# Four-layer graph network: SyncE issues all stores, one phase's one-hots move to ScalarE, a bias product is halved, rows are turned a slot sooner

## The chip, the core and the metric

One core of a Trainium2 chip. The metric is the device time of one execution of the whole program, in microseconds; lower is better. Before the change it is 4757.09 us (median of 3 runs, 4745.98 to 4758.61).

## The reference

`x` has 100000 nodes of 64 features; 50000 edges (`src`, `dst`, sorted by `dst`) have a type and a weight. Four layers follow each other, each of the form x = x + layer(relu(layernorm(x))):

```
h = relu(layernorm(x)); x = x + sage1(sage0(h))         # sage: relu(h @ W_self + mean_of_neighbours(h) @ W_neigh + b)
h = relu(layernorm(x)); x = x + segment_sum(h[dst], src)              # edges reversed
h = relu(layernorm(x)); x = x + relu(sum_r segment_sum((h[src] @ weight[r]) where type == r, dst) + h @ self_loop_w.T)
h = relu(layernorm(x)); x = x + segment_sum(h[src] * edge_weight[:, None], dst)
```

Every output row depends on gathered rows, so each layer reads its rows by index from HBM and adds them up by destination.

## The kernel before

`load_weights` and `place_edges` come first (some 1130 us): edges are ranked and scattered into tables sorted by destination block, while the first dense layer is made of `x` and written as Y0 and S0. Then five calls of `phase` follow, each over all nodes, with a barrier between them:

- A: sums gathered rows of Y0, averages, adds S0 rows, turns the result, multiplies with the second sage weights, writes Y1 (for neighbours) and S1 (self). `bias` is `b1`, whose neighbour half is zero for every chunk: the row is laid out as 4 x (64 zeros, 64 bias values).
- B: sums gathered rows of Y1, averages, adds S1 and `x`, writes X1.
- C: gathers rows of X1, normalises them on the edge side, adds them to X1, writes X2 and the normalised H4 (`chained`, `norm`).
- D: gathers rows of H4, multiplies by the type's weights in pairs of chunks, adds the product of the node's own H4 rows (turned on TensorE), adds X2, writes X3 (`relational`).
- E: gathers rows of X3, normalises, weights, adds to X3, writes the output (`chained`).

A phase goes in slots, some 208 each. A slot takes one block of 512 nodes (tiles of 128 x 256) or a part of one, and two chunks of 128 gathered edges. For each slot TensorE multiplies one-hot rows (`place`) with spread rows (`spread`) into `ps_sum` (`front`, line 683), and VectorE adds that to the running block (`add_up`, 927). `place` is made either by VectorE in one operation (861) or, in the phases listed in `BY_ACT` (27), by ScalarE in three Abs and one Relu (`placing`, 754).

Each engine runs its own list of stages per slot, given to `steps` (593) as (stage, ahead): in slot n the stage works on slot n + ahead, and within a slot the stages run in the order of the list. Buffers are four deep (`U`), the loop has four slots per turn. Semaphores tie the engines. GpSimd gathers all 392 chunks of a phase on its own, one indirect DMA each (672), and tells in groups of eight; `spreading` (852) waits for a group every four slots.

SyncE fetches rows with `fetch_block` (650): a register load of the block number (652), a wait until the buffer is free, a DMA of 128 KB (654). Stores are made by `store` (625): a register load (628), a wait for the finished tile, one DMA (635) or two in A (632); in C `store_normed` (638) stores two tiles in every other slot. Before the change ScalarE issues the stores of A, B, C and E (lines 816 to 829), as the last stages of its slot, and SyncE those of D.

In A, `product` (715) puts the bias into all 512 columns of `ps_mix` with a product of three bf16 rows (719), then adds two products of 256 columns (721). In D, `turn` (703) turns the own rows 6 slots ahead as the last stage of TensorE's slot; ScalarE copies them out (`evacuate`, 799, also 6 ahead); `front`, 5 ahead, multiplies them (692) at its start.

Of the kernel before, what the change touches and what calls it, by code (L numbers as in the profile page):

```python
# [5 lines left out]
N, D, E, REL = 100000, 64, 50000, 8  # L6
C, K, U = 4, 3, 4
# [16 lines left out]
PC = 16  # L24
NP = NB * BLK // (128 * PC)
FREED = 1024
BY_ACT = ("C", "E",)
FAR = 1.0e6
EPS = 1e-5
ROUND = float(3 << 22)  # L30
# [454 lines left out]
def phase(nc, io, keepers, tag, a, rows_of, h_of, x_of, weights, bias, x_to, h_to,  # L485
          degrees=False, weighted=False, relational=False, sage=False, norm=True, edge_norm=False, chained=False):

    with ExitStack() as ctx:
# [10 lines left out]
        by_act = tag in BY_ACT  # L499
# [13 lines left out]
        if weights:  # L513
            turned = sb(q("turned"), [128, 2, 2, 128])
# [18 lines left out]
        if bias:  # L533
            ps_mix = [ps(q(f"ps_mix{k}"), [128, 512]) for k in range(2)]
# [11 lines left out]
        n_out = 2 if bias else int(x_to is not None) + int(h_to is not None)  # L546
        S = lambda name: [sem(q(f"{name}{u}")) for u in range(U)]
        own_in, x_in, stored, h_stored = S("own_in"), S("x_in"), S("stored"), S("h_stored")
# [65 lines left out]
        def land(eng, sems, per_use, ahead):  # L614

            count = eng.value_load(iters[0:1, 0:1], min_val=NG, max_val=-(-SMAX // U))
            for u in range(U):
                eng.wait_ge(sems[u], (count + (ahead + U - 1 - u) // U) * 16 * per_use)
                eng.sem_inc(taken, 1)
# [5 lines left out]
        def store(eng):  # L625

            def stage(n, u, r):
                b = eng.value_load(ids[0:1, 1, bass.ds(n, 1)], min_val=0, max_val=NB + U - 1)  # L628
                until(eng, added[u] if chained else mixed[u], r + 1)
                if bias:  # L630
                    for k in range(2):
                        eng.dma_start(view(io[h_to[k]])[bass.ds(b, 1), :, :].rearrange("b p w -> (b p) w"), made[:, u, k, :]).then_inc(stored[u], 16)
                for t, src in () if bias else ((x_to, xn), (None if norm else h_to, hn)):
                    if t is not None:
                        eng.dma_start(view(io[t])[bass.ds(b, 1), :, :].rearrange("b p w -> (b p) w"), src[:, u, :]).then_inc(stored[u], 16)  # L635
            return stage
# [11 lines left out]
        @block.sync  # L648
        def _(sp):
            def fetch_block(t, dst, arrived, used, first_only=False):  # L650
                def stage(n, u, r):
                    b = sp.value_load(ids[0:1, 3 if first_only else 0, bass.ds(n, 1)], min_val=0, max_val=NB + U)
                    until(sp, used[u], r)
                    sp.dma_start(dst[:, u, :], view(io[t])[bass.ds(b, 1), :, :].rearrange("b p w -> (b p) w")).then_inc(arrived[u], 16)
                return stage

            own_ahead, x_ahead = lead if relational else 5, 8 if chained else norm_lead + 3
            steps(sp, [*([(fetch_block(h_of, hb, own_in, turn_out if relational else whole, relational), own_ahead)] if own else []),
                       *([(fetch_block(x_of, xb, x_in, summed if chained else mixed, chained), x_ahead)] if x_of else []),
                       *([(store(sp), 0)] if relational else [])])  # L660
            if relational:
                land(sp, stored, n_out, 0)
            if own:
                land(sp, own_in, 1, own_ahead)
            if x_of:
                land(sp, x_in, 1, x_ahead)
# [14 lines left out]
        @block.tensor  # L681
        def _(pe):
            def front(n, u, r):
                until(pe, placed[u], r + 1)
                until(pe, spread_made[u], r + 1)
                v, c = before(u, r, 2)
                until(pe, added[v], c)
                p = ps_sum[u % 2]
                if relational:
                    until(pe, turn_out[u], r + 1)  # L690
                    for j in range(2):
                        nc.tensor.matmul(p[:, j * 128:(j + 1) * 128], turned[:, u % 2, j, :], keepers[weights][:, 1, :],
                                         start=(j == 0), stop=False, skip_group_check=True)
                if chained:
                    until(pe, x_in[u], (r + 1) * 16)
                    nc.tensor.matmul(p[:, 0:W], ident[:, :], xb[:, u, :], start=True, stop=False)  # L696
                for k in range(K):
                    rows = spread[:, (u - 1) % U, 1, :, :] if k == 0 else spread[:, u, k - 1, :, :]
                    mm = nc.tensor.matmul(p[:, 0:sums], place[:, u, k, :], rows.rearrange("p c d -> p (c d)"),  # L699
                                          start=(k == 0 and not relational and not chained), stop=(k == K - 1), skip_group_check=relational)  # L700
                mm.then_inc(summed[u], 1)

            def turn(n, u, r):
                if relational:
                    until(pe, own_in[u], (r + 1) * 16)
                else:
                    until(pe, whole[u], r + 1)
                v, c = before(u, r, len(ps_turn))
                until(pe, turn_out[v], c)
                t = hb if relational else whole_sum  # L710
                for j in range(2):
                    tr = nc.tensor.transpose(ps_turn[u % len(ps_turn)][:, j, :], t[:, u, j * 128:(j + 1) * 128], ident[:, :])
                tr.then_inc(turn_made[u], 1)

            def product(n, u, r):
                until(pe, turn_out[u], r + 1)
                v, c = before(u, r, 2)
                until(pe, mixed[v], c)
                nc.tensor.matmul(ps_mix[u % 2][:, :], keepers["ones3"][:, :], keepers[bias][:, :], start=True, stop=False, skip_group_check=True)
                for j in range(2):  # L720
                    mm = nc.tensor.matmul(ps_mix[u % 2][:, j * 256:(j + 1) * 256], turned[:, u % 2, j, :],
                                          keepers[weights][:, :, :, :].rearrange("p c s d -> p (c s d)"), start=False, stop=(j == 1), skip_group_check=True)
                mm.then_inc(product_made[u], 1)


            def transpose(m, u, r):
                until(pe, kinds_made, m + 1)
                pe.sem_inc(taken, 1)
                until(pe, kinds_out, m - 1)
                for k in range(2):  # L730
                    for j in range(2):
                        t = nc.tensor.transpose(ps_kind[u % 2][:, 2 * k + j, :], by_kind[:, u % 2, k, j * 128:(j + 1) * 128], ident[:, :])  # L732
                t.then_inc(kinds_turned, 1)

            def multiply(m, u, r):
                until(pe, received, m - 1)
                pe.sem_inc(taken, 1)
                until(pe, kinds_out, m + 1)
                for k in range(2):
                    for j in range(2):  # L740
                        mm = nc.tensor.matmul(ps_msg[u % 2][:, k * 128:(k + 1) * 128], kind_turned[:, u % 2, 2 * k + j, :],
                                              keepers["w_rel"][:, j:REL // 2:2, :], start=(j == 0), stop=(j == 1))
                mm.then_inc(messages, 1)

            if relational:
                steps(pe, [(transpose, 13, "pair"), (front, 5), (multiply, 12, "pair"), (turn, 6)])
            elif bias:
                steps(pe, [(product, 1), (turn, 2), (front, 5)])
            else:
                steps(pe, [(front, 5)])  # L750

        @block.scalar
        def _(act):
# [58 lines left out]

            of_edges = [(edge_squares, 14, "group"), (edge_root, 11, "group")] if edge_norm else []
            if relational:
                steps(act, [(kinds_evacuate, 13, "pair"), (evacuate, 6), (receive, 12, "pair"), *([(placing, 7)] if by_act else [])])
            elif norm:
                steps(act, [(root, 1), (squares, 2), (placing, 7), *of_edges, (store(act), 2), (store_normed(act), 0)])
            elif bias:
                steps(act, [(activate, 1), (evacuate, 2), *([(placing, 7)] if by_act else []), (store(act), 0)])
            elif sage:  # L820
                steps(act, [*([(placing, 7)] if by_act else []), (store(act), 0)])
            else:
                steps(act, [(placing, 7), *of_edges, (store(act), 2)])
            if chained:
                land(act, stored, 1, 2)
                if norm:
                    land(act, h_stored, 1, 0)
            elif not relational:
                land(act, stored, n_out, 0)

        @block.vector
        def _(dve):
# [350 lines left out]
```

## Time and profile before

| what | value |
|---|---|
| median of 3 runs | 4757.09 us |
| the profiled execution | 4764.02 us |
| its span, first to last instruction | 4762.2 us |
| TensorE busy | 3403.8 us, 71% |
| VectorE busy | 3514.3 us, 74% |
| ScalarE busy | 1459.8 us, 31% |
| GpSimd busy | 3077.8 us, 65% |
| mean granted TensorE clock | 0.874 of full |
| SyncE's DMA queue (q1) | 252.16 MB, 17.6% of the 16 DMA engines' time |
| ScalarE's DMA queue (q10) | 214.52 MB, 12.8% |

The five phases differ, so shares over the whole span say little; stretches of 100 us from the middle of each phase are read instead. In the tables, PE is TensorE, PEld its weight loads, DVE VectorE, ACT ScalarE, POOL GpSimd, SP SyncE; a q behind the name (SPq, ACTq) is that engine's instruction queue, where DMA issues and waits stand that do not count as busy. Phases A, B, C, D and E lie at about 1140 to 1785, 1788 to 2472, 2477 to 3315, 3319 to 4152 and 4158 to 4762 us.

### The profile page before, as it was taken

What the parts mean: (1) busy time and instruction counts of PE and PEld (TensorE: products, weight loads), DVE (VectorE), ACT (ScalarE), POOL (GpSimd) and SP (SyncE); (2) the same over time, 40 slices, a digit from 0 to 9 for tenths busy, and PEclk for the clock granted to TensorE, in tenths of its full rate; (3) what the DMA queues carried; (4) which work ended last, traced back from release to release, by engine and by line L of the source; (5) the groups of instructions that cost most, each with busy time, mean ns of one, the idle gap of its engine ahead of it and who ended that gap; (6) DMA issues with size and microseconds to landing.
All of it is one profiled execution on the core that took longest, in us unless ns stands there. A gap on an engine that the chain in (4) does not pass through costs nothing. (4 is left out here: it accounts for less than half of the span.)

```text
span 4762.2 us, 96046 instructions
## 1 busy us (share of the span) xinstructions
PE 3403.8 (71%) x16137; PEld 2469.3 (52%) x16137; DVE 3514.3 (74%) x9598; ACT 1459.8 (31%) x3623; POOL 3077.8 (65%) x2754
## 2 busy tenths in 40 slices
PE   4888888812999994555545656565899999657777
PEld 3444444411777773333334444443788888545556
DVE  6888888832999986877877888886677777556665
ACT  1222222200333220000005555554333333156666
POOL 2777777777777707888837777300888881077772
PEclk9777777755999997988888898988999999979999
DMA  1222222201555544555543444333344443334444
GB/s 41 90 94 85 91 93 85 85 11 44 159 159 159 160 136 116 147 142 143 145 122 105 125 126 124 111 103 100 99 126 124 126 125 109 101 92 123 121 121 116
DMA packets 536419, 533.48 MB, mean 112 GB/s; under 512 B 107794, under 2 KB 485906, under 8 KB 536340
## 3 DMA queue, kind: packets, MB, share of 16 engines
q1 hardware_dynamic: 255284, 252.16, 17.6%
q10 hardware_dynamic: 193248, 214.52, 12.8%
q0 software_dynamic: 87808, 66.01, 8.0%
q14 instruction: 61, 0.50, 0.0%
q8 instruction: 18, 0.29, 0.0%
HBM read 288.61 MB, written 243.70 MB: 112 GB/s over the span
## 5 line engine op out<-in xcount | busy, mean ns | idle before, releaser
L672 POOL DMA_INDIRECT far<-X,edges x784 | 836.2, 1067 | 509.2 <-POOLq L48 270.8
L672 POOL DMA_INDIRECT far<-Y,edges x784 | 919.5, 1173 | 357.3 <-issue 227.1
L672 POOL DMA_INDIRECT far<-H,edges x392 | 516.3, 1317 | 414.7 <-POOLq L48 295.4
L699 PE MATMUL B_ps_sum<-B_spread,B_place 128*128 128x256 f32 x1278 | 378.6, 440 | 312.2 <-issue 147.6
L152 POOL DMA_INDIRECT placed_dst<-load,row x392 | 401.7, 1025 | 189.6 <-issue 119.3
L699 PEld LDWEIGHTS B_ps_sum<-B_spread,B_place 128*128 128x128 f32 x1278 | 258.1, 216 | 432.6 <-issue 256.6
L152 POOL DMA_INDIRECT placed_src<-load,row x392 | 402.6, 1027 | 119.5 <-issue 119.5
L351 DVE SCALAR_TENSOR_TENSOR junk<-iota,blk,acc 128x208 f32<-128x208 f32 x784 | 333.5, 426 | 155.8 <-PE acc L213 133.7
L699 PE MATMUL A_ps_sum<-A_spread,A_place 128*128 128x260 f32 x1278 | 318.0, 385 | 155.3 <-DVE A_spread L870 154.2
L696 PE MATMUL C_ps_sum<-C_xb,ident 128*128 128x256 f32 x418 | 160.8, 470 | 356.2 <-DVE C_spread L870 229.7
L699 PE MATMUL C_ps_sum<-C_spread,C_place 128*128 128x256 f32 x1254 | 358.0, 429 | 0.0
L699 PE MATMUL E_ps_sum<-E_spread,E_place 128*128 128x256 f32 x1278 | 331.1, 398 | 0.0
L699 PEld LDWEIGHTS A_ps_sum<-A_spread,A_place 128*128 128x128 f32 x1278 | 227.9, 192 | 181.8 <-issue 154.4
L699 PE MATMUL D_ps_sum<-D_spread,D_place 128*128 128x256 f32 x1278 | 313.1, 381 | 0.0
L696 PEld LDWEIGHTS C_ps_sum<-C_xb,ident 128*128 128x128 f32 x418 | 71.9, 213 | 447.6 <-issue 446.9
L193 PE MATMUL rows<-w_sage,turned 128*128 128x256 f32 x784 | 302.0, 522 | 0.0
L211 PE MATMUL acc<-block_hot,not_before 128*128 128x208 bf16 x782 | 230.3, 310 | 94.7 <-DVE junk L351 85.7
L699 PEld LDWEIGHTS C_ps_sum<-C_spread,C_place 128*128 128x128 f32 x1254 | 271.3, 216 | 46.7
L696 PE MATMUL E_ps_sum<-E_xb,ident 128*128 128x256 f32 x426 | 148.3, 431 | 184.2 <-DVE E_spread L870 144.2
L699 PEld LDWEIGHTS E_ps_sum<-E_spread,E_place 128*128 128x128 f32 x1278 | 257.6, 202 | 39.7
L912 DVE TENSOR_TENSOR D_by_kind<-far,D_kind 128x512 f32 (+1 forms) x196 | 135.6, 692 | 187.2 <-PE D_ps_kind L732 168.0
L758 ACT ACTIVATE E_apart<-iota,base 128x128 f32<-128x128 f32 x645 | 211.8, 391 | 144.6 <-issue 143.7
(247 smaller groups left out, 7881.6 us busy)
## 6 DMA issues: line engine op xcount, KB each, us to landing
D_hb<-H SPq DMA_DIRECT2D x216, 128.0 KB
E_xb<-X SPq DMA_DIRECT2D x216, 128.0 KB
A_hb<-S SPq DMA_DIRECT2D x213, 128.0 KB
B_hb<-S SPq DMA_DIRECT2D x213, 128.0 KB
D_xb<-X SPq DMA_DIRECT2D x213, 128.0 KB
B_xb<-in_x SPq DMA_DIRECT2D x212, 128.0 KB
C_xb<-X SPq DMA_DIRECT2D x212, 128.0 KB
out_x<-E_agg ACTq DMA_DIRECT2D x210, 128.0 KB
```

Source lines behind the costliest of these rows:

```text
L152: nc.gpsimd.indirect_dma_start(out=io["tab"][a], out_offset=bass.IndirectOffsetOnAxis(ap=row[:, a, t:t + 1], axis=0), in_=load[a][:, t, :] ...
L193: mm = nc.tensor.matmul(out[:, k * 256:(k + 1) * 256], turned0[:, 2 * q + k, :], keepers["sage0"][:, :, :, :].rearrange("p c s d -> p (c s ...
L211: nc.tensor.matmul(acc[a][:, 0:NBP], not_before[:, :], hot[a][:, (c - 1) % G, :], start=False, stop=True, skip_group_check=True)
L351: v.scalar_tensor_tensor(out=junk[a][:, :], in0=iota[:, :], scalar=blk[a][:, bass.ds(t, 1)], in1=acc[a][:, 0:NBP], op0=ALU.is_equal, op1=A ...
L672: nc.gpsimd.indirect_dma_start(out=far[:, c + 1, 0:D], out_offset=None, in_=io[rows_of][0:NB * BLK, :], in_offset=bass.IndirectOffsetOnAxi ...
L696: nc.tensor.matmul(p[:, 0:W], ident[:, :], xb[:, u, :], start=True, stop=False)
L699: mm = nc.tensor.matmul(p[:, 0:sums], place[:, u, k, :], rows.rearrange("p c d -> p (c d)"), start=(k == 0 and not relational and not chai ...
L758: d = nc.scalar.activation(apart[:, u % 2, k, :], iota[:, 0:128], ACT.Abs, bias=base[:, bass.ds(n, 1), k:k + 1].rearrange("p a k -> p (a k)"))
L912: v.tensor_tensor(by_kind[:, u % 2, :, :].rearrange("p k (r d) -> p k r d", d=D), far[:, bass.ds(m * 2 + 1, 2), 0:D].unsqueeze(2).to_broad ...
```

## The change

Four edits:

- `B` joins `BY_ACT`: in phase B the one-hot tiles `place` are made by ScalarE (`placing`, 7 slots ahead) and no longer by VectorE.
- SyncE issues the stores of all phases, behind its fetches of the same slot; it also waits for them at the end of a phase. In C its list becomes fetch X1, store X2, store H4.
- In A the bias product comes last and covers only the self half of each chunk, 256 of 512 columns; the first of the two other products now starts the accumulation.
- In D the own rows are turned and copied out 7 slots ahead, not 6.

```diff
-BY_ACT = ("C", "E",)
+BY_ACT = ("B", "C", "E",)
@@ phase, block.sync
             steps(sp, [*([(fetch_block(h_of, hb, own_in, turn_out if relational else whole, relational), own_ahead)] if own else []),
                        *([(fetch_block(x_of, xb, x_in, summed if chained else mixed, chained), x_ahead)] if x_of else []),
-                       *([(store(sp), 0)] if relational else [])])
-            if relational:
-                land(sp, stored, n_out, 0)
+                       (store(sp), 2 if chained else 0), *([(store_normed(sp), 0)] if norm else [])])
+            land(sp, stored, n_out if not norm else 1, 2 if chained else 0)
+            if norm:
+                land(sp, h_stored, 1, 0)
@@ product
-                nc.tensor.matmul(ps_mix[u % 2][:, :], keepers["ones3"][:, :], keepers[bias][:, :], start=True, stop=False, skip_group_check=True)
                 for j in range(2):
-                    mm = nc.tensor.matmul(ps_mix[u % 2][:, j * 256:(j + 1) * 256], turned[:, u % 2, j, :],
-                                          keepers[weights][:, :, :, :].rearrange("p c s d -> p (c s d)"), start=False, stop=(j == 1), skip_group_check=True)
+                    nc.tensor.matmul(ps_mix[u % 2][:, j * 256:(j + 1) * 256], turned[:, u % 2, j, :],
+                                     keepers[weights][:, :, :, :].rearrange("p c s d -> p (c s d)"), start=(j == 0), stop=False, skip_group_check=True)
+                mm = nc.tensor.matmul(ps_mix[u % 2][:, :].rearrange("p (c s d) -> p c s d", s=2, d=D)[:, :, 1, :], keepers["ones3"][:, :],
+                                      keepers[bias][:, :].rearrange("p (c s d) -> p c s d", s=2, d=D)[:, :, 1, :], start=False, stop=True, skip_group_check=True)
                 mm.then_inc(product_made[u], 1)
@@ TensorE's stages
-                steps(pe, [(transpose, 13, "pair"), (front, 5), (multiply, 12, "pair"), (turn, 6)])
+                steps(pe, [(transpose, 13, "pair"), (front, 5), (multiply, 12, "pair"), (turn, 7)])
@@ ScalarE's stages
             if relational:
-                steps(act, [(kinds_evacuate, 13, "pair"), (evacuate, 6), (receive, 12, "pair"), *([(placing, 7)] if by_act else [])])
+                steps(act, [(kinds_evacuate, 13, "pair"), (evacuate, 7), (receive, 12, "pair"), *([(placing, 7)] if by_act else [])])
             elif norm:
-                steps(act, [(root, 1), (squares, 2), (placing, 7), *of_edges, (store(act), 2), (store_normed(act), 0)])
+                steps(act, [(root, 1), (squares, 2), (placing, 7), *of_edges])
             elif bias:
-                steps(act, [(activate, 1), (evacuate, 2), *([(placing, 7)] if by_act else []), (store(act), 0)])
-            elif sage:
-                steps(act, [*([(placing, 7)] if by_act else []), (store(act), 0)])
-            else:
-                steps(act, [(placing, 7), *of_edges, (store(act), 2)])
-            if chained:
-                land(act, stored, 1, 2)
-                if norm:
-                    land(act, h_stored, 1, 0)
-            elif not relational:
-                land(act, stored, n_out, 0)
+                steps(act, [(activate, 1), (evacuate, 2), *([(placing, 7)] if by_act else [])])
+            elif by_act:
+                steps(act, [(placing, 7), *of_edges])
```

## Rows read from the trace of the kernel before

**Rows 1.** Equal stretches of A to E and E's end: busy us, clock, DMA share, GB/s

```profile
1300.00:1400.00 100.00, 100.00 (x446) 71.05 (x445) 93.60 (x275) 29.65 (x68) 77.74 (x74) 1.00 0.55 159
2000.00:2100.00 100.00, 57.41 (x192) 38.97 (x192) 80.63 (x192) 0.00 (x0) 80.81 (x64) 0.88 0.51 143
2700.00:2800.00 100.00, 62.04 (x208) 43.85 (x208) 80.58 (x174) 53.07 (x143) 78.06 (x73) 0.86 0.45 126
3600.00:3700.00 100.00, 94.10 (x642) 84.27 (x641) 76.54 (x188) 34.56 (x106) 81.70 (x61) 1.00 0.45 124
4400.00:4500.00 100.00, 76.32 (x300) 59.13 (x299) 62.91 (x122) 61.90 (x165) 77.45 (x74) 0.93 0.44 120
4690.00:4760.00 70.00, 59.11 (x256) 46.91 (x256) 37.22 (x71) 47.50 (x127) 0.00 (x0) 1.00 0.39 120
```

The columns are the length, then busy us and (records) of PE, PEld, DVE, ACT, POOL.

**Rows 2.** Groups by line in B, 2000 to 2100 us: busy, mean ns | idle before

```profile
L672 POOL DMA_INDIRECT far<-Y,edges x64 | 82.4, 1288 | 19.5 <-issue 19.5
...
L870 DVE TENSOR_TENSOR B_spread<-far,B_hot 128x512 f32 x32 | 22.0, 688 | 17.8 <-POOLq L677 17.8
```

**Rows 3.** Groups by line, whole span: D's product of its own turned rows

```profile
L692 PE MATMUL D_ps_sum<-w_own,D_turned 128*128 128x128 f32 x852 | 145.9, 294 | 67.3 <-ACT D_turned L804 52.6 <-DVE D_spread L870 14.7
```

**Rows 4.** Waits in C, 2700 to 2800 us: total us, times, longest us

```profile
ACT C_st L774 <- issue: 39.1, 13, 3.1
...
DVE C_st L997 <- ACT C_sq L769: 6.7, 7, 1.0
DVE C_edge_st L896 <- ACT C_edge_st L797: 4.4, 6, 0.7
```

**Rows 5.** SyncE's DMA issues in D's last part, in order: start us, us

```profile
4109.64 0.34 SPq L654 DMA_DIRECT2D D_hb<-H  x1
...
4113.27 0.33 SPq L654 DMA_DIRECT2D D_hb<-H  x1
4114.43 0.33 SPq L654 DMA_DIRECT2D D_xb<-X  x1
4115.59 0.36 SPq L635 DMA_DIRECT2D X<-D_xn  x1
4116.78 0.33 SPq L654 DMA_DIRECT2D D_hb<-H  x1
...
4124.35 0.34 SPq L654 DMA_DIRECT2D D_hb<-H  x1
```

**Rows 6.** Waits of SyncE's queue, whole span: total us, times, longest us

```profile
SPq L654 <- DVE D_xn L970: 13.8, 50, 0.7
```

**Rows 7.** ScalarE's DMA issues in A, in order: start us, us

```profile
1401.95 0.35 ACTq L632 DMA_DIRECT2D Y<-A_made  x1
1402.39 0.40 ACTq L632 DMA_DIRECT2D S<-A_made  x1
```

**Rows 8.** SyncE's DMA issues in B, in order: start us, us

```profile
2041.38 0.33 SPq L654 DMA_DIRECT2D B_hb<-S  x1
2042.47 0.33 SPq L654 DMA_DIRECT2D B_xb<-in_x  x1
```

**Rows 9.** Groups by line in E, 4400 to 4500 us: busy, mean ns | idle before

```profile
L758 ACT ACTIVATE E_apart<-iota,base 128x128 f32<-128x128 f32 x109 | 35.9, 391 | 25.8 <-issue 25.8
...
L763 ACT ACTIVATE E_place<-E_apart 128x384 f32<-128x384 f32 x37 | 19.3, 523 | 13.4 <-PE E_ps_sum L699 12.3 <-ACT E_apart L758 0.2
```

**Rows 10.** B in order of time, all engines: start us, us [idle before]

```profile
2040.75 0.94 POOL L672 DMA_INDIRECT far<-Y,edges  x1 [0.31 <-issue]
...
2043.40 2.16 POOL L672 DMA_INDIRECT far<-Y,edges  x1 [0.30 <-issue]
2043.60 0.55 DVE L861 TENSOR_TENSOR B_place<-base,B_behind 128x384 f32<-128x384 f32 x1
```

**Rows 11.** TensorE in A, in order: start us, us

```profile
1352.77 0.38 PE L719 MATMUL A_ps_mix<-b,ones 3*128 3x512 bf16 x1
1353.08 0.48 PE L721 MATMUL A_ps_mix<-w_sage,A_turned 128*128 128x256 f32 x1
```

## Prediction

> **What bounds the kernel now.** I read the table of equal stretches first [rows 1]. One slot of a phase issues a fixed number of TensorE records (A 13, B 6, C 8, D 24, E 8), so their counts give the time of a slot: A 100/(446/13) = 2.92 us, B 100/(192/6) = 3.12, C 3.85, D 3.74, E 2.67, and 2.19 in E's last 70 us. What sets each differs. In A, TensorE is busy throughout at the full clock. In B no compute engine is full, and VectorE waits 17.8 of 100 us for GpSimd before B_spread [rows 2]: a slot needs two gathered chunks, 64 gathers in 100 us are one per 1.56 us, and 2 x 1.56 = 3.12. So B goes at the pace of the gathers. E does so too (74 gathers: 2 x 1.35 = 2.70) until they end. D is TensorE at 94%, with an idle piece before D's own product [rows 3]. In C, VectorE is 81% busy and has some waits for ScalarE [rows 4].
>
> The queue that no busy share shows is SyncE's. The list of its DMA issues in D's last part, where the pair work is over [rows 5], is what the forecast rests on: three issues per slot come 1.16 us apart, 4116.78 - 4113.27 = 3.51 for a slot, and the fourfold loop repeats after 4124.35 - 4109.64 = 14.71 us, 3.68 us per slot, although each issue itself takes 0.33 to 0.36 us. The waits of SyncE in 4050 to 4150 us are an empty list, so this spacing is its own work: a register load of the block number, register arithmetic, the issue. A step costs 3.51/3 = 1.17 us, and the loop's turn (14.71 - 12 x 1.17)/4 = 0.17 per slot. In the middle of D it is already close: its waits for D_xn in the whole phase are 13.8 us [rows 6].
>
> **SyncE issues all stores.** A store step moves from ScalarE to SyncE with its register load, its wait and its DMAs. Per slot SyncE then has:
> - A: one fetch, one store step with two DMAs. The second DMA of a step comes 0.44 us after the first and takes 0.40 [rows 7]; so 1.17 + 1.17 + 0.44 + about 0.05 for the longer issue + 0.17 = 2.98 us (3.00 if all extras count, 2.90 if a step is 1.13).
> - B: two fetches, one store. The nearest rows, B's own, have the second fetch 1.09 us behind the first [rows 8]: 1.17 + 1.09 + 1.18 + 0.17 = 3.61 us. Ends: 3.44 (all steps 1.09) and 3.70.
> - C: one fetch, one store, and every other slot two stores of H4, each with a load of its own: 1.17 + 1.18 + 1.12 + 0.17 = 3.65 us. Ends: 3.44 and 3.70.
> - D: nothing new, 3.68.
> - E: 1.17 + 1.18 + 0.17 = 2.51 us.
>
> Whatever waits behind it: a store stands in program order ahead of the next slot's fetches, so x and S fetches now queue behind `mixed`, `added` or `normed`. They are four to five buffers of lead ahead of use, so the wait costs nothing as such; the number of steps does.
>
> What this makes of each phase, with about 207 slots each:
> - A: 2.98 against 2.92, +0.06 x 207 = **+14 us** (range -5 to +20, and to +25 with a wait on top).
> - B: gathers no longer matter; 3.61 against 3.12, +0.49 x 207 = **+101 us** (3.44: +66; 3.70: +120).
> - E: while gathers set the pace at 2.70, 2.51 hides below them: 0. Behind the last gather 32 slots run at 2.19 now and at 2.51 then: 0.32 x 32 = **+11 us** (0 to 20). If the cover of the gathers were gone earlier, E would stay at 2.51.
>
> **ScalarE without stores.** In C its square root stands 39.1 us of 100 idle "issue" time behind three store issues, and VectorE waits 6.7 + 4.4 us for the squares and the edges' root [rows 4]. With the stores gone those 11 us per 100 go at best, 3.85 x 0.89 = 3.43 us per slot; SyncE's 3.65 is late next. So 0.20 x 205 = 41 us at best; nothing at worst, if the VectorE-ScalarE round trip remains, or the wait for `normed` in front of the next fetches makes SyncE wait as well. I take most of it, **-30 us** (-50 with a step at 1.12, 0, or +5).
>
> **B's one-hots on ScalarE.** VectorE loses one 0.55 us operation per slot [rows 10]. ScalarE, idle in B, gains three of 0.39 and one of 0.52 us [rows 9]: 1.69 us in a slot of over 3: hidden. A gather of B takes 1.29 us on average [rows 2] plus 0.30 of its own issue [rows 10], one of E comes every 1.35 [rows 1], so gathers would go to some 1.35 us each and a slot to 2.70. That is below 3.61 and brings nothing as long as SyncE sets the pace. The gathers' long mean is contention: those that start just ahead of B's one-hot and spread take 2.16 us, the others 0.94 [rows 10]. The Trainium skill, "SBUF — State Buffer", section "Who interferes with whom", has a VectorE instruction with two inputs in SBUF contend with a GpSimd instruction that reads SBUF. The rows agree, and by that rule alone B would get faster by this change.
>
> **The bias product.** From its start to the next product are 0.31 us [rows 11], for 512 columns. Half the columns save between 0 (if the next weight load then shows) and 0.16 us; I take 0.11. It now ends the group instead of starting it, which bears on nothing else: the same semaphore follows. TensorE's slot in A falls to about 2.81, below SyncE's 2.98, so 0 of it is seen. With SyncE away it would be 0.11 x 207 = 23 us.
>
> **D's turn one slot sooner.** TensorE idles 52.6 us in all for D_turned [rows 3], 0.25 per slot; with the rows turned a slot earlier the copy runs under the message products, and the wait is gone. TensorE alone would go from 3.75 to 3.50. SyncE's 3.68 is late next, and in D it can give up only its 13.8 us of waits for D_xn [rows 6]: **-11 us** (0 to -14). The fetch of these rows keeps its four buffers; the lead to its use shrinks from two slots to one, some 3.7 us, and costs nothing by D's present slack.
>
> **The sum** is 14 + 101 - 30 + 0 - 11 + 11 = +85 us. The profiled execution took 4764.0 us (span 4762.2), 0.15% above the median of 4757.1; it becomes 4849, and the median 4842.
>
> **The rivals.**
> 1. *SyncE is not the bound* (slots go on as if its steps were free). Then A goes to 2.81 (-23), B to 2.70 (-0.42 x 185 slots with gathers = -78), C to 3.43 (-86), D to 3.50 (-48), E 0: 4757 - 235 = 4522. For it: a single issue is only 0.33 us. Against it: 1.17 us of spacing without a wait, over tens of slots [rows 5]. The Trainium skill, "DMA: Bandwidth & Descriptors", section "Issuing engines are not separate DMA queues", calls the sequencer time saved by several issuing engines "usually small relative to the DMA itself"; by that, this rival would hold. Chance 0.07.
> 2. *The steps are shorter than D's.* Each 0.01 us per step takes about 18 us (6 in B, 6 in C, 4 in A, 2 in E and D), so the sum is zero near 1.12 us, and below that the kernel is faster. For it: the 1.09 of [rows 8]. At 1.12: 4757. Chance 0.07, a third of it faster than before by more than the bound below.
> 3. *C gives nothing back*: 4842 + 30 = 4872, and with A's longer end 4880. For it: VectorE is already 81% busy with overheads between its operations. Chance 0.16.
> 4. *Loads now wait in the same DMA queue behind stores* and reach the slots late in the phases with three transfers: D lives with that already at a DMA share of 0.45, B has 0.51, A 0.55. Another 0.15 us per slot of A and B: 4842 + 62 = 4904. Chance 0.04.
>
> The forecast has the remaining 0.66. Range: B's and C's ends move together through the step's cost, 4842 - 45 and 4842 + 45 take in rival 3 and the upper half of rival 2: 4795 to 4890. A measurement of this kernel tells about 0.3% (14 us) from no change. Faster by more: 0.07 + 0.02 = 0.09. Within: 0.05. Slower: 0.86.
>
> **What would show it.** After the change SyncE's issues in B stand 1.1 to 1.2 us apart with no waits and the slot is 3.6 us (TensorE records per 100 us fall from 192 to about 166); A's VectorE and TensorE wait for ScalarE's or SyncE's products and TensorE falls below 100%; B's gathers finish long before B ends; C and D slots are both near 3.65; D_turned no longer holds up TensorE; E's tail has slots of 2.5. The forecast is wrong if SyncE still shows waits in the middle of B, or if the spacing of its steps is below 1.1 us.

## The result, and the profile after

The changed kernel takes 4846.1 us (median of 4 runs, 4843.37 to 4847.87) against 4757.85 of the kernel before (median of 4, 4745.98 to 4760.42): a ratio of 1.019 with a 95% interval of 1.0172 to 1.0208. It is slower, well clear of no change; whether by more or less than 2% the interval leaves open. The forecast was 4842 (4795 to 4890). The profiled execution took 4844.86 us, its span is 4842.6 us, and the mean granted clock 0.861.

The page of the kernel after, its busy times and its two hardware queues (packets, MB, share of 16 engines):

```profile
PE 3448.3 (71%) x16139; PEld 2507.7 (52%) x16139; DVE 3419.7 (71%) x9384; ACT 1741.9 (36%) x4483; POOL 2890.0 (60%) x2754
...
q1 hardware_dynamic: 434420, 415.29, 26.9%
...
q10 hardware_dynamic: 14112, 51.39, 2.7%
```

No compute engine is busy for more than 71% of the span. What moved is the traffic: SyncE's queue q1 now carries 415 MB, before 252, and ScalarE's q10 51 MB, before 215. The table of stretches of the kernel after, in the order A to E, with the columns of [rows 1]:

```profile
1300.00:1400.00 100.00, 94.07 (x425) 68.16 (x423) 89.64 (x259) 28.36 (x65) 77.43 (x75) 1.00 0.53 151
2000.00:2100.00 100.00, 50.30 (x168) 33.67 (x166) 57.62 (x137) 39.40 (x112) 76.52 (x78) 0.90 0.49 133
2800.00:2900.00 100.00, 65.25 (x218) 47.22 (x219) 85.87 (x188) 55.92 (x151) 78.97 (x69) 0.86 0.45 131
3700.00:3800.00 100.00, 95.48 (x651) 85.53 (x651) 77.89 (x190) 35.72 (x111) 78.94 (x70) 1.00 0.46 129
4400.00:4500.00 100.00, 75.81 (x304) 58.99 (x305) 63.82 (x123) 59.09 (x167) 76.83 (x77) 0.95 0.44 123
```

B's TensorE records fell from 192 to 168 in 100 us, and VectorE there is busy 57.6%, before 80.6%: all compute engines wait. A fell from 446 to 425, C and D rose (208 to 218, 642 to 651).

How long each phase is, I read from the first gather of one phase to the first of the next, in GpSimd's list in order of time (start us, us, [idle before]). Of the kernel after, B's and C's first:

```profile
1815.90 2.56 POOL L673 DMA_INDIRECT far<-Y,edges  x1 [142.06 <-POOLq L48]
```

```profile
2607.40 2.56 POOL L673 DMA_INDIRECT far<-X,edges  x1 [284.91 <-POOLq L48]
```

So B takes 2607.40 - 1815.90 = 791.5 us. GpSimd had been idle for 284.9 us before C's first gather: B's gathers had long ended. All phases, with the forecast's own terms (us; "slot" is the time of one slot in the steady part, from the counts of TensorE records or from SyncE's list):

| | A | B | C | D | E |
|---|---|---|---|---|---|
| before | 646.1 | 688.9 | 842.2 | 839.1 | 604.1 |
| after | 676.6 | 791.5 | 804.6 | 824.3 | 606.3 |
| difference | +30.5 | +102.6 | -37.6 | -14.8 | +2.2 |
| forecast | +14 | +101 | -30 | -11 | +11 |
| slot after, forecast | 3.07, 2.98 | 3.63, 3.61 | 3.64, 3.65 | 3.69, 3.68 | 2.63, 2.70 |

The part ahead of A became 2.5 us shorter, so the sum is +80 us in the profiled executions.

That SyncE's steps are the pace of B is told by its list of DMA issues in order of time (start us, us), kernel after:

```profile
2000.25 0.33 SPq L654 DMA_DIRECT2D B_hb<-S  x1
2001.34 0.33 SPq L654 DMA_DIRECT2D B_xb<-in_x  x1
2002.51 0.35 SPq L635 DMA_DIRECT2D X<-B_xn  x1
2003.78 0.33 SPq L654 DMA_DIRECT2D B_hb<-S  x1
...
2006.02 0.35 SPq L635 DMA_DIRECT2D X<-B_xn  x1
2007.75 0.34 SPq L654 DMA_DIRECT2D B_hb<-S  x1
...
2014.75 0.33 SPq L654 DMA_DIRECT2D B_hb<-S  x1
```

Three issues a slot, 1.1 to 1.3 us apart, and after every fourth slot the loop's turn (2006.02 to 2007.75). Four slots take 2014.75 - 2000.25 = 14.50 us, 3.63 each. The waits of SyncE in 2000 to 2100 us are an empty list, as they are in the stretches of A, C and D above. Its waits in the phases (whole span; us in total, times, longest) are few:

```profile
...
SPq L654 <- PE E_ps_sum L700: 70.4, 37, 36.4
SPq L654 <- PE C_ps_sum L700: 46.9, 5, 36.4
...
SPq L654 <- DVE A_whole_sum L953: 26.2, 2, 24.6
SPq L654 <- DVE B_whole_sum L953: 22.4, 2, 21.7
```

Nearly all of this lies in the first 60 us of a phase, while its first slots fill; only in E, where the gathers set the pace, are there short waits in the middle. The other engines wait for what SyncE has not yet begun. The list of waits in B, 2000 to 2100 us, has these of VectorE, for the fetch of `x` and for an earlier store out of the same buffer:

```profile
DVE B_xn L964 <- DMA B_xb<-in_x: 13.4, 9, 2.0
DVE B_xn L964 <- DMA X<-B_xn: 9.8, 9, 1.4
```

and the gathers are no longer in anyone's way; the group of GpSimd in the same 100 us (busy, mean ns | idle before):

```profile
L673 POOL DMA_INDIRECT far<-Y,edges x78 | 76.7, 984 | 23.8 <-issue 22.3 <-DMA far<-Y,edges 1.5
```

A gather of B now takes 0.98 us where it took 1.29 [rows 2], and nothing of that is seen in the time, since SyncE sets the slot.

In D, TensorE's wait for its own turned rows is gone. The group by line, whole span, against 52.6 us in [rows 3]:

```profile
L693 PE MATMUL D_ps_sum<-w_own,D_turned 128*128 128x128 f32 x852 | 136.3, 283 | 5.8 <-DVE D_spread L864 2.9 <-issue 2.0 <-DVE D_place L855 1.0
```

A is where the forecast's slot was too short. SyncE's issues in A, kernel after:

```profile
1499.71 0.35 SPq L654 DMA_DIRECT2D A_hb<-S  x1
1500.90 0.33 SPq L632 DMA_DIRECT2D Y<-A_made  x1
1501.33 0.38 SPq L632 DMA_DIRECT2D S<-A_made  x1
...
1511.90 0.35 SPq L654 DMA_DIRECT2D A_hb<-S  x1
```

Four slots take 12.19 us, 3.05 each; over the whole phase it is 3.07.

In E, GpSimd's last gather tells where the tail begins; kernel after:

```profile
4751.99 1.03 POOL L673 DMA_INDIRECT far<-X,edges  x1 [0.30 <-issue]
```

From E's first gather (4236.28) to this one are 515.7 us, and 90.6 to the end; before, 526.7 (4158.15 to 4684.83) and 77.4. In the tail SyncE's fetches give the slot:

```profile
4762.10 0.33 SPq L654 DMA_DIRECT2D E_xb<-X  x1
...
4772.15 0.33 SPq L654 DMA_DIRECT2D E_xb<-X  x1
```

These are four slots in 10.05 us, 2.51 each.

### The profile page after: what moved, and what is told of

Its sections match the earlier page's. It is cut to its first block and busy times, and to the rows that moved or that the text cites. A ratio compares the mean times of both kernels' runs of the same rounds, so it can differ in the third digit from the quotient of the medians.

```text
span 4842.6 us, 97718 instructions
## 1 busy us (share of the span) xinstructions
PE 3448.3 (71%) x16139; PEld 2507.7 (52%) x16139; DVE 3419.7 (71%) x9384; ACT 1741.9 (36%) x4483; POOL 2890.0 (60%) x2754
## 5 line engine op out<-in xcount | busy, mean ns | idle before, releaser
L673 POOL DMA_INDIRECT far<-Y,edges x784 | 802.8, 1024 | 389.7 <-issue 226.8
L700 PE MATMUL B_ps_sum<-B_spread,B_place 128*128 128x256 f32 x1278 | 412.7, 470 | 378.3 <-issue 272.5
L673 POOL DMA_INDIRECT far<-H,edges x392 | 452.2, 1154 | 370.4 <-POOLq L48 251.2
L700 PEld LDWEIGHTS B_ps_sum<-B_spread,B_place 128*128 128x128 f32 x1278 | 275.4, 231 | 515.2 <-issue 477.0
L700 PE MATMUL A_ps_sum<-A_spread,A_place 128*128 128x260 f32 x1278 | 328.0, 393 | 183.3 <-DVE A_spread L864 150.6
L700 PE MATMUL C_ps_sum<-C_spread,C_place 128*128 128x256 f32 x1254 | 375.7, 445 | 0.0
L700 PEld LDWEIGHTS C_ps_sum<-C_spread,C_place 128*128 128x128 f32 x1254 | 286.4, 228 | 53.6
L964 DVE SCALAR_TENSOR_TENSOR B_xn<-B_whole_sum,B_xb 128x256 f32<-128x256 f32 x209 | 88.8, 425 | 290.5 <-DMA B_xb<-in_x 116.3
L812 ACT ACTIVATE A_made<-A_ps_mix 128x512 f32<-128x512 f32 x209 | 124.8, 597 | 452.4 <-PE A_ps_mix L723 409.4
L765 ACT ACTIVATE B_place<-B_apart 128x384 f32<-128x384 f32 x215 | 112.4, 523 | 470.9 <-PE B_ps_sum L700 467.5
```

The costliest lines, as they stand in the source:

```text
L673: nc.gpsimd.indirect_dma_start(out=far[:, c + 1, 0:D], out_offset=None, in_=io[rows_of][0:NB * BLK, :], in_offset=bass.IndirectOffsetOnAxi ...
L765: nc.scalar.activation(place[:, u, :, :], apart[:, u % 2, :, :], ACT.Relu, bias=1.0, scale=-1.0).then_inc(placed[u], 1)
L812: nc.scalar.activation(made[:, u, :, :].rearrange("p s (c d) -> p c s d", d=D), ps_mix[u % 2][:, :].rearrange("p (c s d) -> p c s d", s=2, ...
L964: v.scalar_tensor_tensor(out=xn[:, u, :], in0=rest, scalar=0.0, in1=xb[:, u, :], op0=ALU.max, op1=ALU.add).then_inc(mixed[u], 1)
```

## The experiments

The theory after the result: SyncE is a serial processor of steps of 1.17 us, one per DMA with a block number, and the phase with most steps is paced by it. Its rivals: the stores cost by what they do to transfers (DMA queue, bandwidth), or B lost by its other edit, the one-hots on ScalarE. The lengths of the phases in all kernels, read as above from the one profiled execution of each (us). A phase whose code is the same in two kernels can still differ by up to some 10 us (D with the turn at 7: 822 to 832), so only differences beyond that count:

| kernel | A | B | C | D | E |
|---|---|---|---|---|---|
| before | 646 | 689 | 842 | 839 | 604 |
| after | 677 | 792 | 805 | 824 | 606 |
| B's stores back | 676 | 595 | 813 | 832 | 608 |
| all stores back | 662 | 598 | 838 | 822 | 605 |
| stores alone | 676 | 792 | 806 | 838 | 603 |
| light steps | 649 | 675 | 746 | 772 | 594 |
| bias whole and first, all stores back | 646 | 598 | 838 | 824 | 602 |
| bias halved and first, all stores back | 665 | 599 | 838 | 822 | 603 |
| light steps, B's stores back | 649 | 592 | 747 | 773 | 596 |
| light steps, turn at 6 | 648 | 675 | 747 | 826 | 598 |
| A's one-hots on ScalarE too | 614 | 594 | 748 | 768 | 600 |
| the same, bias whole | 645 | 593 | 747 | 768 | 602 |

### B's stores back on ScalarE

The changed kernel with `store` of B as the last stage of ScalarE's slot again:

```diff
-                       (store(sp), 2 if chained else 0), ...
+                       *([(store(sp), 2 if chained else 0)] if tag not in STORED_BY_ACT else []), ...
...
+            out = [(store(act), 0)] if tag in STORED_BY_ACT else []      # STORED_BY_ACT = ("B",)
```

> The changed kernel, with phase B's stores alone issued by ScalarE again. Theory (the number of SyncE's steps sets the slot): B has two steps left, 2.4 us per slot, so its gathers set the pace at about 2 x 1.35 = 2.70 us; B goes from 791 to some 600 us and the whole to 4846 - 190 = 4655. Rival (loads queue behind stores in the DMA engines, whichever engine issues them, or ScalarE's one-hots hold B up): the same bytes move and ScalarE does more, so B stays over 750 us and the whole over 4800.

4664.14 us, one run, against 4759.45 of the kernel before on the same chip (median of 7). B went from 792 to 595 us: the third step of SyncE cost 197 us. The whole gained only 182, because C and D, which this edit does not touch, took 8 us more each; SyncE shows no wait in either, and its slot in D was 3.72 us where the changed kernel has 3.69. What makes its steps that much longer there is open. The stretch 2000 to 2100 us of this kernel (columns of [rows 1]):

```profile
2000.00:2100.00 100.00, 62.04 (x221) 43.31 (x222) 76.47 (x186) 55.29 (x147) 77.44 (x75) 0.93 0.61 170
```

and its group of VectorE by line in the same stretch:

```profile
L873 DVE TENSOR_TENSOR B_spread<-far,B_hot 128x512 f32 x38 | 26.1, 686 | 19.5 <-POOLq L680 19.5
```

Gathers are the pace again: 75 in 100 us, one per 1.33, two to a slot of 2.7, and VectorE waits 19.5 us for GpSimd (the releaser behind the last bar). The same bytes move, at a higher DMA share than with the stores on SyncE (0.61 against 0.49), so neither bandwidth nor transfers had been the limit. In B this kernel differs from the one before by the one-hots alone, so these, unmasked, are worth 689 - 595 = 94 us (the forecast's first rival had 78). A gather takes 1.05 us here on average where it took 1.29 [rows 2]. The Trainium skill, "SBUF — State Buffer", section "Who interferes with whom", says that a VectorE instruction with two inputs in SBUF contends with a GpSimd instruction that reads SBUF; the shorter gathers agree with it, though no run here shows the port itself.

### All stores back on ScalarE

The same for A, B, C and E, with `store_normed` in C: only the other three edits remain.

```diff
+STORED_BY_ACT, NORMED_BY_ACT = ("A", "B", "C", "E"), ("C",)
```

> The changed kernel with all stores of A, B, C and E issued by ScalarE again; the other three edits stay. Theory: A is TensorE's again with the smaller bias product, 2.81 to 2.85 us per slot (A 626 us against 646 before); B 600 us at the pace of its gathers (689 before); C 842 as before; D 824, SyncE's three steps setting 3.68; E 604. Sum with the first part 1139 + 626 + 600 + 842 + 824 + 604 = 4635. Rival (the other edits bring nothing or cost): 4745 or more.

4666.96 us (4 runs, 4663.77 to 4669.2), ratio 0.9806 with an interval of 0.9789 to 0.9822. C is back at 838 us, and so are VectorE's waits for ScalarE of [rows 4], of which the changed kernel shows none in its stretch of C (kernel of this section, 2700 to 2800 us):

```profile
DVE C_st L1000 <- ACT C_sq L773: 6.7, 7, 1.0
DVE C_edge_st L899 <- ACT C_edge_st L801: 4.4, 6, 0.7
```

So C's gain of 38 us came from ScalarE's relief. B stays at 598. A came out as neither theory had it: 662 us, a slot of 3.00, where the bias product was to leave TensorE a slot of 2.81. The stretch of A of this kernel:

```profile
1300.00:1400.00 100.00, 96.72 (x436) 70.14 (x434) 92.53 (x267) 28.76 (x66) 77.14 (x76) 1.00 0.55 155
```

and all of SyncE's waits in it:

```profile
SPq L655 <- DVE A_whole_sum L962: 53.0, 33, 2.1
```

SyncE waits half the time and TensorE is below 100%. VectorE is at 92.5%, and its list of waits has 1.3 us only; but it has as little (1.6 us) before the change, where TensorE set the pace, so the list does not decide. That VectorE sets the pace is left over here by exclusion, at 3.00 us, slower than TensorE's 2.92 before. The runs on the bias and on A's one-hots below test it.

### The stores alone

The kernel before with its stores on SyncE, and nothing else of the change.

```diff
-BY_ACT = ("B", "C", "E",)
+BY_ACT = ("C", "E",)
...
+                nc.tensor.matmul(ps_mix[u % 2][:, :], keepers["ones3"][:, :], keepers[bias][:, :], start=True, ...)
...
-            ..., (multiply, 12, "pair"), (turn, 7)])
+            ..., (multiply, 12, "pair"), (turn, 6)])
-            ..., (evacuate, 7), ...
+            ..., (evacuate, 6), ...
```

> The kernel before with nothing changed but the stores, which SyncE issues. Theory: everything but the stores is hidden in the changed kernel except D's turn (15 us), so A 677, B 790, C 805, D 839, E 606: 4846 + 15 = 4861. Rival (part of the loss comes from the other edits, for example from B's one-hots on ScalarE or the bias product at the end of its group): under 4830.

4853.95 us, one run. A 675.8 and B 792.0 us are those of the whole change (676.6, 791.5): beside SyncE's pace, the halved bias and the one-hots bring 0. Its gathers in B are quick as well, 74 in 77.5 us busy from 2000 to 2100 us, though VectorE makes the one-hots there. So the one-hots alone do not make a gather long; that gathers meet VectorE's work less often in slots of 3.63 us is a guess that no run tests. D is 838.0 against 824.3 with the turn one slot sooner, 13.7 us; the other kernels with the turn at 7 and full steps have 822 to 832, so it is worth some 6 to 16 us there.

### Light steps

The strongest test of the theory: every DMA stays where the change puts it, in the same order and size, and only the register arithmetic of a step is made smaller. The block number comes by a plain register load. In the records of the two traces, the register arithmetic (0.152 us) and the check of the bounds (0.018) that follow each load in the changed kernel become one move (0.034 us); the load itself stays at 0.27 to 0.30 us. The two were not taken out separately.

```diff
-                b = eng.value_load(ids[0:1, 1, bass.ds(n, 1)], min_val=0, max_val=NB + U - 1)
+                eng.load(register, ids[0:1, 1, bass.ds(n, 1)])
+                b = eng.snap(register, min_val=0, max_val=NB + U - 1)
```

> The changed kernel with the same DMAs in the same order, but each step of SyncE reads its block number with a plain register load and no bounds instruction. In the trace of the changed kernel the arithmetic and the bounds instruction take 0.20 + 0.06 us of a step of 1.17; about 0.12 of it should go. Theory: B 3.63 to 3.27 us per slot, A 3.07 to 2.83, C 3.62 to 3.45, D 3.68 to 3.50 (TensorE next), E's end a little: about -200 us, 4646. Rival (DMA queue or bytes): nothing changes, 4846.

4580.23 us (4 runs, 4575.17 to 4580.53), ratio 0.9626 with an interval of 0.961 to 0.9642. This is 266 us below the changed kernel, and SyncE still issues all stores. SyncE's issues in B of this kernel:

```profile
2002.91 0.34 SPq L662 DMA_DIRECT2D B_hb<-S  x1
2003.92 0.33 SPq L662 DMA_DIRECT2D B_xb<-in_x  x1
2004.91 0.36 SPq L640 DMA_DIRECT2D X<-B_xn  x1
...
2011.80 0.33 SPq L662 DMA_DIRECT2D B_hb<-S  x1
```

Nine steps in 8.89 us: 0.99 each, where the changed kernel has (2003.78 - 2000.25)/3 = 1.18. The issue itself is the same 0.33 to 0.36. Its stretches of A to D:

```profile
1300.00:1400.00 100.00, 97.08 (x446) 71.74 (x446) 93.80 (x276) 29.66 (x69) 77.74 (x74) 1.00 0.54 159
...
2000.00:2100.00 100.00, 54.11 (x197) 36.86 (x195) 69.06 (x164) 45.70 (x130) 76.63 (x77) 0.95 0.53 153
2700.00:2800.00 100.00, 68.33 (x237) 51.65 (x238) 90.03 (x198) 59.46 (x160) 79.89 (x67) 0.88 0.46 138
3500.00:3600.00 100.00, 97.60 (x688) 90.46 (x689) 82.87 (x203) 37.54 (x115) 80.19 (x66) 1.00 0.47 135
```

B is still SyncE's (three steps, 3.07 us a slot, 675 us, no waits in the list). In A, C and D SyncE waits again (12.3, 10.2 and 11.6 us of 100), and each went to about its next limit: C to 3.38 us a slot (the forecast's first rival had 3.43), D to 3.49 (3.50). A, with the halved bias, is at 649 us, against 646 before the change. With the DMAs unchanged, the size of the step alone explains these 266 us; I had expected it to shrink by 0.12 us, and it shrank by 0.19.

### The bias product whole, then halved, in its old place

Both on top of "all stores back", to find why A lost 16 us there. First the product of 512 columns ahead of the others, as before the change; then only the self half, but ahead:

```diff
+                nc.tensor.matmul(ps_mix[u % 2][:, :], keepers["ones3"][:, :], keepers[bias][:, :], start=True, ...)
                 for j in range(2):
...
-                mm = nc.tensor.matmul(... [:, :, 1, :], keepers["ones3"][:, :], ... [:, :, 1, :], start=False, stop=True, ...)
```

> The kernel of all_stores_back with the bias product as it was before: first in its group, all 512 columns. There A took 662 us (3.00 us per slot) where TensorE alone would allow 2.85. Theory 1 (the edit of the bias product is what slowed A): A is 646 again. Theory 2 (something else in that kernel, such as the order of issue): A stays at 660.

> The kernel of all_stores_back with the bias product first in its group but over the self half alone. Theory a (the place at the end of the group is what costs): A 630 to 646. Theory b (VectorE free of TensorE runs into its own slower loop of 3.00 us, its register loads stretched, as soon as TensorE's slot is under it): A 655 to 665, wherever the bias stands, as long as it is the half.

4648.47 and 4668.92 us, one run each (before on that chip: 4760.12). A is 646 and 665 us. So it is the half itself, not its place at the end: with 512 columns TensorE is at 100% and sets 2.91 us a slot; with half of them TensorE is at 96.7%, and the slot is 3.00. VectorE's large operations have about the same means in both (A_spread 693 ns, A_place 551, A_agg 482 and 480), so what grew is between its operations. In the records of the two traces VectorE's register loads of block numbers take 434 ns on average with the half and some 306 with the whole. That the loads grow is measured; that they are what lengthens the slot is argued, and what stretches them is not settled. The 3.00 us is no fixed limit of VectorE either: with light steps and the same half product the slot of A is 2.93 us, with loads of some 343 ns.

### Light steps with B's stores back

The two largest effects together.

> The kernel of light_steps with phase B's stores on ScalarE. light_steps has B at 675 us, still at SyncE's pace of 3.07. Theory: B falls to the gathers' pace, 595 us, the other phases stay: 4580 - 80 = 4500. Rival (SyncE's steps no longer matter once they are light): 4570 or more.

4497.74 us (5 runs, 4493.92 to 4501.76), ratio 0.9447 with an interval of 0.9434 to 0.946. B is 592 us, at the gathers' pace; the other phases are those of light steps.

### Light steps with the turn at 6 again

```diff
-            ..., (multiply, 12, "pair"), (turn, 7)])
+            ..., (multiply, 12, "pair"), (turn, 6)])
-            ..., (evacuate, 7), ...
+            ..., (evacuate, 6), ...
```

> The kernel of light_steps with D's rows turned and copied out 6 slots ahead, as before the change. Theory (the earlier turn saves TensorE 0.25 us per slot, which SyncE hid in the changed kernel): D goes from 772 back to 825 to 835, TensorE waiting 0.23 us per slot for D_turned again; the whole 4635. Rival (D's gain in light_steps comes from SyncE alone): D under 785.

4633.35 us, one run. D is 826 us against 772: once SyncE is out of the way, the turn one slot sooner is worth 54 us, 0.26 per slot, against 14 in the change itself. The group by line, whole span, first of this kernel and then of light steps:

```profile
L701 PE MATMUL D_ps_sum<-w_own,D_turned 128*128 128x128 f32 x852 | 145.6, 294 | 58.6 <-ACT D_turned L814 57.5 <-DVE D_spread L872 1.1
```

```profile
L701 PE MATMUL D_ps_sum<-w_own,D_turned 128*128 128x128 f32 x852 | 137.7, 284 | 16.9 <-DVE D_spread L872 15.0 <-DVE D_place L863 1.0 <-issue 0.7
```

TensorE's 57.5 us of waiting for D_turned in the first, none in the second, stand against the 54 us.

### A's one-hots on ScalarE too, with the bias halved and whole

If VectorE is A's limit, then taking its one-hot away must show the halved bias at last. On top of light steps with B's stores back:

```diff
-BY_ACT = ("B", "C", "E",)
+BY_ACT = ("A", "B", "C", "E",)
```

> The kernel of light_b_act with phase A's one-hots made by ScalarE too. Theory (in A the halved bias product brings nothing because VectorE's own loop, 2.93 to 3.00 us, is next): with 0.55 us less per slot on VectorE, TensorE's 2.81 us sets the pace; A falls from 649 to some 625 us, the whole from 4498 to 4474. Rival (ScalarE, now 2.7 us busy per slot with its turn of the product, or the product's wait for it becomes the bound): A stays at 645 or gets longer.

> The kernel of a_hot_by_act with the bias product first and over all 512 columns, as before the change. Theory (half the columns are worth 0.11 us of TensorE per slot, once nothing else is next): A 646 at 2.91 us per slot, 20 us more than a_hot_by_act. Rival (ScalarE sets the pace of both): the two are equal within 5 us.

4466.0 us (4 runs, 4462.58 to 4469.65), ratio 0.9382 with an interval of 0.9367 to 0.9398; with the bias whole 4491.68 (4 runs, 4490.09 to 4493.04), ratio 0.9437, interval 0.9422 to 0.9453. The stretch of A, first halved, then whole:

```profile
1300.00:1400.00 100.00, 99.83 (x470) 75.15 (x469) 85.64 (x253) 81.51 (x217) 76.52 (x78) 1.00 0.59 167
```

```profile
1300.00:1400.00 100.00, 100.00 (x447) 71.30 (x446) 81.09 (x240) 77.82 (x208) 76.46 (x78) 1.00 0.57 160
```

With the one-hots gone from VectorE, A falls from 649 to 614 us, so VectorE had set its pace. TensorE is full in both, at 470 and 447 records: 2.77 and 2.91 us a slot. A takes 614.2 and 645.0 us: half the columns are worth 30.8 us, 0.15 per slot. The halved product, which cost 16 us in "all stores back" and nothing beside SyncE's steps, is a gain of 31 once SyncE and VectorE are both relieved. This kernel is the best of all that were run.

## Why the forecast was right, and where it was not

- **SyncE as the bound: right, and shown.** B was forecast at 3.61 us a slot and +101 us, measured 3.63 and +102.6. The cause is shown from two sides: taking the third step away gives 197 us back, making the steps shorter with all DMAs in place gives 117 in B (792 to 675). The first rival, with 4522 us, falls for this change. The fourth, loads waiting behind stores in the same DMA queue, falls too: with light steps the DMAs are the same, and 266 us go. The Trainium skill, "DMA: Bandwidth & Descriptors", section "Issuing engines are not separate DMA queues", calls the sequencer time saved by several issuers "usually small relative to the DMA itself"; the trace doesn't agree here, where SyncE spends 1.17 us per DMA of 128 KB and a store of H4 of that size lands 1.7 us after its issue (median).
- **A: the step was mis-sized.** "1.17 + 1.17 + 0.44 + about 0.05 + 0.17 = 2.98" was mis-sized: 3.07, and +30.5 us for +14, above the end of its range of +25. Its terms add up to 3.00, not 2.98, which is 4 us; the rest is in the steps. On average over the phase the fetch to Y takes 1.23 us (1.17 in the sum), Y to S 0.44 (0.44), and S to the next fetch, with the loop's share, 1.41 (1.39). That SyncE paces A was right; 0.09 us x 207 = 19 us of its price were missing.
- **The bias product: 0 seen was right, the value behind it was not.** "TensorE's slot in A falls to about 2.81" and "with SyncE away it would be 23 us" left out the next limit. [rows 1] had VectorE at 93.6% in A. With the stores back on ScalarE it was 16 us of loss, and only with VectorE relieved the gain, 31 us, near the upper bound of 0.16 per slot rather than the 0.11 taken.
- **B's one-hots: right.** 0 beside SyncE (792.0 without them, 791.5 with), and 2.71 us a slot with the third step gone, forecast 2.70.
- **C: right in its mechanism.** SyncE's 3.65 was to be late next; measured 3.64, without a wait of SyncE in the stretch, and -38 us for -30: nearly the whole difference of the two slots came (41 us), where I had taken most of it. With light steps C went to 3.38.
- **D: right.** 3.69 for 3.68, -14.8 us for -11; the comparison with the stores alone gives the turn 13.7 of these, within some 5 us either way. Behind them lay 54.
- **E: the tail right, the sum not.** The tail grew by 90.6 - 77.4 = 13 us for the 11 forecast, with slots of 2.51 us as forecast. But the part ahead of it, taken as unchanged (2.70 a slot, 0 us), became 11 us shorter: 77 gathers in 100 us for 74 in [rows 1]. So +11 became +2. The runs tie this to E's stores: the same part takes 524 to 527 us in the four kernels whose E stores are on ScalarE and 512 to 524 in the eight where SyncE issues them; a gather of it takes 1.04 us on average before and with all stores back, 1.01 after the change. How the stores act on a gather was not tried.
- The misses, +16 in A, +2 in B, -8 in C, -4 in D, -9 in E and -2.5 ahead of A, nearly cancel: the profiled executions are 81 us apart, the medians 88, for a forecast of 85. The total is closer than its parts, and that much is luck.

## What to carry to other kernels

Count an instruction queue like an engine: steps per slot times the spacing read from a stretch without waits, and the loop's turn on top; an engine whose busy share says nothing can be the pace of everything. Before a queue's work is moved away, look at what one step consists of, since the same DMAs with less register arithmetic per step gave 266 us. An edit measured as worthless or harmful may be covered by the bound of the moment (the halved bias: 0, then -16, then +31 us; the turn: 14, then 54), so try it again when the bound has moved.

## What was not expected of the hardware

- Of SyncE's 1.18 us per DMA step only 0.33 to 0.36 are the issue; a plain register load in place of one with arithmetic and a check of the bounds took 0.19 us off each step.
- With the stores on ScalarE, A's slot is 3.00 us where TensorE is not full and 2.91 where it is, with VectorE's large operations of the same length in both. VectorE's register loads average 434 and 306 ns in the two cases; the cause is open.
